# Feed-forward hidden tiles in pairs: the up bias as a matmul, one relu per bank, low parts read from PSUM

### Which function is being tuned?

```python
def ffn(x1, ...):                                   # hidden size 1024, model size 256
    w_up = dequant4bit(w_up_q, w_up_scale).T
    y1 = x1 @ w_up + b_up + x1 @ w_up_lora_a @ w_up_lora_b
    x2 = jax.nn.relu(y1)
    w_down = dequant4bit(w_down_q, w_down_scale).T
    return x2 @ w_down + b_down + x2 @ w_down_lora_a @ w_down_lora_b

x = x + attn_a(layernorm(x))      # linear attention with decay, 16 heads
x = x + ffn(layernorm(x))
x = x + attn_b(layernorm(x))      # attention by random features, rotary positions
x = x + ffn(layernorm(x))
```

### What does the change do?

The up bias becomes part of the product. The loaded table of low-rank factors gets four free rows more that hold the bias of two tiles each in a high and a low part, and one ScalarE copy keeps them as `bias_r`; a table of ones, laid behind the selection table, says which half of a bank takes which row. Two tiles of 256 tokens share a bank (four tiles of 128 tokens for "0o"), and one matmul of 512 columns (two of 256 for "0o") opens each bank with the bias. ScalarE reads a whole bank once, relu into the high part. VectorE then makes the low part in one instruction, max(PSUM, 0) minus the high part, for "0o" as well. The ring of full relu copies, the casts and GpSimd's low parts are gone. Two of the four bias matmuls of a 256-token stage are issued before the product's first tile, two ahead of tile 4.

```diff
+        def hidden_group(k, i):
+            if k == "0o":
+                return S[i][:, :].rearrange("p (m n) -> p m n", m=4), slice(4 * i, 4 * i + 4), OTH
+            return U[i][:, :].rearrange("p (m n) -> p m n", m=2), slice(2 * i, 2 * i + 2), slice(0, OWN)
+        HIDDEN_GROUPS = {"0": 4, "0o": 2, "1": 4}
+        def hidden_rest(dve, k, i):
+            ps, ms, cols_ = hidden_group(k, i)
+            dst = h_lo_oth[:, ms, :] if k == "0o" else h_lo_own[:, ms, :]
+            dve.wait_ge(s[f"h_hi{k}"], i + 1)
+            dve.scalar_tensor_tensor(out=dst, in0=ps, scalar=0.0, in1=low(h_hi[:, ms, cols_]), op0=ALU.max, op1=ALU.subtract).then_inc(s[f"h_lo{k}"], 1)
...
-            pool.tensor_scalar(sel_r[:], cst[:, C_SEL:C_ALL].unsqueeze(2).broadcast_to([P, 2 * SEL_TILES, QB]), 1.0, 0.0,
+            pool.tensor_scalar(sel_r[:], cst[:, C_SEL:C_ALL].unsqueeze(2).broadcast_to([P, 2 * SEL_TILES + ONES, QB]), 1.0, 0.0,
...
-            def others_low(m):
-                pool.wait_ge(s["relu_full0o"], m + 1)
-                pool.tensor_tensor(h_lo_oth[:, m, :], h_full[:, m % 3, 0:P], low(h_hi[:, m, OTH]), ALU.subtract).then_inc(s["h_lo0o"], 1)
...
+            act.activation(bias_r[:], low(lora_r[:, 0:BIAS_COLS]), ACT.Copy).then_inc(s["bias_r"], 1)
...
-            def hidden(k, cols_, m0=0, m1=HT):
-                n = cols_.stop - cols_.start
-                for m in range(m0, m1):
-                    bias = vec[:, V_BUP + m:V_BUP + m + 1]
-                    act.wait_ge(s[f"up_done{k}"], m + 1)
-                    if m % 2 == 0 or k == "0o":
-                        act.activation(h_hi[:, m, cols_], up_out(k, m)[:, 0:n], ACT.Relu, bias=bias)
-                    if m >= 3:
-                        act.wait_ge(s[f"h_lo{k}"], m - 2)
-                    act.activation(h_full[:, m % 3, 0:n], up_out(k, m)[:, 0:n], ACT.Relu, bias=bias).then_inc(s[f"relu_full{k}"], 1)
+            def hidden(k, i):
+                ps, ms, cols_ = hidden_group(k, i)
+                act.wait_ge(s[f"up_done{k}"], i + 1)
+                act.activation(h_hi[:, ms, cols_], ps, ACT.Relu).then_inc(s[f"h_hi{k}"], 1)
...
             def hidden_low(k):
-                cols_ = slice(0, OWN)
-                for m in range(HT):
-                    dve.wait_ge(s[f"relu_full{k}"], m + 1)
-                    if m % 2:
-                        dve.tensor_copy(h_hi[:, m, cols_], h_full[:, m % 3, :]).then_inc(s[f"h_hi{k}"], 1)
-                        dve.wait_ge(s[f"h_hi{k}"], m // 2 + 1)
-                    dve.tensor_tensor(h_lo_own[:, m, :], h_full[:, m % 3, :], low(h_hi[:, m, cols_]), ALU.subtract).then_inc(s[f"h_lo{k}"], 1)
+                for i in range(HIDDEN_GROUPS[k]):
+                    hidden_rest(dve, k, i)
...
             normalise("2", [x2[:, t, :] for t in range(2)], range(2))
+            hidden_rest(dve, "0o", 0)
             split_lo("2", KT, slice(0, OWN), features(T[1]))
...
             differ(1, 0)
+            hidden_rest(dve, "0o", 1)
             mixes(0, 0)
...
+            def up_biases(k, groups):
+                for i in groups:
+                    if k == "0o":
+                        for j in range(2):
+                            pe.matmul(S[i][:, j * OWN:(j + 1) * OWN], bias_r[:, (2 * i + j) * P:(2 * i + j + 1) * P],
+                                      ones_r.rearrange("p (m n) -> p m n", m=2)[:, :, 0:P], start=j == 0, stop=False)
+                    else:
+                        pe.matmul(U[i][:, :], bias_r[:, i * P:(i + 1) * P], ones_r, start=True, stop=False)
             def ffn_up(k, n_hi, cols_, m0=0, m1=HT):
                 if m0 == 0:
-                    feat_by_high([U[0][:, 0:n], U[1][:, 0:n]], up_hi, up_lo, [0, P], cols_, f"hi{k}", 1 if k == "1o" else KT)
+                    if k == "1":
+                        pe.wait_ge(s["bias_r"], 1)
+                    up_biases(n_hi, (0, 1))
+                    feat_by_high([up_out(n_hi, m) for m in range(2)], up_hi, up_lo, [0, P], cols_, f"hi{k}", 1 if k == "1o" else KT, first=False)
...
-                    if k == "1" and m == 2:
-                        pe.wait_ge(s["o_lo"], 3)
...
-                    if m >= 4:
-                        pe.wait_ge(s[f"relu_full{n_hi}"], m - 1 if k == "1o" and m >= 6 else m - 3)
+                    if n_hi != "0o" and m == 4:
+                        up_biases(n_hi, (2, 3))
...
-                        pe.wait_ge(s[f"h_lo{k}"], m + 1)
+                        pe.wait_ge(s[f"h_lo{k}"], m // (4 if k == "0o" else 2) + 1)
...
-            pe.wait_ge(s["relu_full0"], HT)
...
-            pe.wait_ge(s["relu_full0o"], 4)
```

More of the change, by code:

```diff
@@ L54 @@
 SEL_TILES = KT + HT
-C_ALL = C_SEL + 2 * SEL_TILES
+C_ONES = C_SEL + 2 * SEL_TILES
+ONES = 2 * OWN // QB
+C_ALL = C_ONES + ONES
 C2_COS, C2_SIN, C2_BLOCK_E = 0, OWN, 2 * OWN
@@ L75 @@
 DS_HALF = DN_SCALES // 2
+R_BIAS = LK + 8
+BIAS_COLS = HT // 2 * P
 WB = 2 * (D + P) + P
@@ L117, in shape_constants @@
     c[R_DS + DS_HALF:R_DS + 2 * DS_HALF, C_LOW + 1] = -1
+    c[R_BIAS + 2:R_BIAS + 4, C_LOW] = -1
+    for j in range(2):
+        c[[R_BIAS + j, R_BIAS + 2 + j], C_ONES + j * ONES // 2:C_ONES + (j + 1) * ONES // 2] = 1
     for i in range(UP_SCALES):
@@ L166, in hybrid_block @@
         dn_f, dn_hi, dn_lo = sb("dn_f", [P, HT, D]), sb("dn_hi", [P, HT, D], F32R), sb("dn_lo", [P, HT, D], F32R)
-        sel_r = sb("sel_r", [P, 2 * SEL_TILES, QB], F32R)
+        sel_r = sb("sel_r", [P, 2 * SEL_TILES + ONES, QB], F32R)
+        ones_r = sel_r[:, 2 * SEL_TILES:, :].rearrange("p b q -> p (b q)")
+        bias_r = sb("bias_r", [P, BIAS_COLS], F32R)
         def carve(tensor, *shapes):
@@ L210, in hybrid_block @@
         h_hi = sb("h_hi", [P, HT, NQ], F32R)
-        x2, h_full, xres, v_b = carve(sb("after", [P, HT * NQ]), (3, D), (3, OWN), (2, D), (2, P))
+        x2, xres, v_b = carve(sb("after", [P, HT * NQ]), (3, D), (2, D), (2, P))
         rope, = carve(qT[:].rearrange("p g n -> p (g n)"), (2, OWN))
@@ L225, in hybrid_block @@
         for n in ("ident_in table_in x_in0 x_in1 x_in2 qkv_in0 qkv_in1 vec_in row_in lora_in up_in dn_in out_in wb_in wo_in table2_in moved_in0 moved_in1 "
-                  "y_out0 y_out1 lora_hi lora_lo sel_r slopes_neg exps_small exps decay_ready qkv_hi qkv_lo "
+                  "y_out0 y_out1 lora_hi lora_lo bias_r sel_r slopes_neg exps_small exps decay_ready qkv_hi qkv_lo "
                   "out_hi out_lo wb_hi wb_lo wo_hi wo_lo scale_ps ab_ps scaled dequantised up_hi up_lo dn_hi dn_lo v_zero r_block "
@@ L236, in hybrid_block @@
         for k in ("0", "0o", "1"):
-            for n in "up_done relu_full h_hi h_lo down_done".split():
+            for n in "up_done h_hi h_lo down_done".split():
                 s[n + k] = ctx.enter_context(nc.semaphore(n + k))
@@ L312, in hybrid_block @@
         OTH_FIRST, OTH_EARLY = 5, 6
-        OTH_MOVED = 4
         OTH = slice(OWN, NQ)
         def up_out(k, m):
-            return S[m % 2] if k == "0o" and m >= 4 else U[m % 4]
+            if k == "0o":
+                return S[m // 4][:, m % 4 * P:(m % 4 + 1) * P]
+            return U[m // 2][:, m % 2 * OWN:(m % 2 + 1) * OWN]
+        def hidden_group(k, i):
[8 more added lines that the diff above has]
+            dve.scalar_tensor_tensor(out=dst, in0=ps, scalar=0.0, in1=low(h_hi[:, ms, cols_]), op0=ALU.max, op1=ALU.subtract).then_inc(s[f"h_lo{k}"], 1)
         def pv_out(sl, g):
@@ L450, in _ @@
             pool.tensor_tensor(wo_lo[:], wo_f[:], low(wo_hi[:]), ALU.subtract).then_inc(s["wo_lo"], 1)
-            def others_low(m):
-                pool.wait_ge(s["relu_full0o"], m + 1)
-                pool.tensor_tensor(h_lo_oth[:, m, :], h_full[:, m % 3, 0:P], low(h_hi[:, m, OTH]), ALU.subtract).then_inc(s["h_lo0o"], 1)
-            for m in range(OTH_EARLY):
-                others_low(m)
             for f in range(2):
@@ L475, in pair_sum @@
                 pool.tensor_tensor(pair[:, 0], pair[:, 0], pair[:, 1], ALU.add).then_inc(s["prod_pair"], 1)
-            others_low(6)
-            others_low(7)
             pool.wait_ge(s["phase_ready"], 2)
@@ L608, in _ @@
             attended(3)
-            def hidden(k, cols_, m0=0, m1=HT):
-                n = cols_.stop - cols_.start
-                for m in range(m0, m1):
-                    bias = vec[:, V_BUP + m:V_BUP + m + 1]
-                    act.wait_ge(s[f"up_done{k}"], m + 1)
-                    if m % 2 == 0 or k == "0o":
-                        act.activation(h_hi[:, m, cols_], up_out(k, m)[:, 0:n], ACT.Relu, bias=bias)
-                    if m >= 3:
-                        act.wait_ge(s[f"h_lo{k}"], m - 2)
-                    act.activation(h_full[:, m % 3, 0:n], up_out(k, m)[:, 0:n], ACT.Relu, bias=bias).then_inc(s[f"relu_full{k}"], 1)
-                    if k == "0" and m == 1:
-                        weights_high(7)
-            hidden("0", slice(0, OWN))
+            def hidden(k, i):
+                ps, ms, cols_ = hidden_group(k, i)
```

(39 more changed lines are left out.)

### What did one profiled run look like?

One profiled execution on the slowest core, in us unless ns is written; L12 is line 12 of the kernel. 1 busy time (PEld: TensorE's weight loads), 2 busy tenths in 40 slices (PEclk: granted clock), 3 DMA queues, 4 the chain that ended last, 5 costly groups with the idle time before them and its releaser, 6 DMA issues.

```text
span 125.3 us, 2190 instructions; the slowest of 8 cores (122.2 to 125.3 us)
## 1 busy us (share of the span) xinstructions
PE 104.4 (83%) x822; PEld 86.9 (69%) x822; DVE 86.3 (69%) x192; ACT 65.2 (52%) x154; POOL 60.2 (48%) x58
## 2 busy tenths in 40 slices
PE   1903699999979998799549999999957799989991
PEld 1202498797435765399538998999947688979990
DVE  0049772787999779976999556548999973847511
ACT  4004398999942475586234047536980545139300
POOL 6001960491855999797990045260988740000000
PEclk9995558999999999999975699999999999999999
DMA  2999999950000210000000001000000000000011
GB/s 54 215 269 303 311 200 299 351 187 8 3 0 0 30 59 0 0 0 5 0 0 0 0 7 35 5 0 0 3 0 5 3 0 0 5 0 0 0 42 42
DMA packets 2762, 7.64 MB, mean 61 GB/s; under 512 B 448, under 2 KB 1088, under 8 KB 2496
## 3 DMA queue, kind: packets, MB, share of 16 engines
q1 hardware_dynamic: 2464, 6.73, 18.5%
q10 hardware_dynamic: 288, 0.79, 2.9%
HBM read 7.12 MB, written 0.26 MB: 59 GB/s over the span
## 4 chain that ended last, share of the span: by engine, by line
PE 58%; DVE 29%; DMA 6%; issue 3%; ACT 1%; SPq 0%; DVEq 0%; ACTq 0%
PE bank L1063 8%; PE bank L1065 7%; PE bank L1064 7%; DMA xin<-x 6%; PE bank L1221 4%; DVE h_lows L902 4%; PE bank L1174 3%; PE bank L1072 3%; PE bank L1399 3%; DVE v_pad L294 3%; DVE rs_t L703 3%; PE bank L1103 2%; DVE xn L722 2%; PE bank L1078 2%; DVE h_hi L900 2%
## 5 line engine op out<-in xcount | busy, mean ns | idle before, releaser
L1063 PE MATMUL bank<-dn_hi,h_hi 128*128 128x256 f32 x40 | 12.9, 323 | 3.3 <-DVE h_lows L902 3.3
L620 ACT ACTIVATE after<-bank,vec 128x256 f32<-128x256 f32 (+1 forms) x24 | 10.0, 445 | 5.8 <-DVE h_lows L902 5.8
L1221 PE MATMUL bank<-q_heads,kT 128*128 128x512 f32 x24 | 12.1, 605 | 0.7 <-DVE attending L267 0.7
L1064 PE MATMUL bank<-dn_hi,h_lows 128*128 128x256 f32 x40 | 12.4, 309 | 0.0
L1065 PE MATMUL bank<-dn_lo,h_hi 128*128 128x256 f32 x40 | 12.3, 307 | 0.0
L1063 PEld LDWEIGHTS bank<-dn_hi,h_hi 128*128 128x128 f32 x40 | 8.7, 218 | 4.0 <-DVE h_lows L902 4.0
L902 DVE TENSOR_TENSOR h_lows<-after,h_hi 128x256 fp32r<-128x256 f32 x16 | 9.8, 632 | 2.2 <-ACT after L620 1.9
L1072 PE MATMUL bank<-cst,xn 128*128 128x128 f32 x22 | 5.2, 345 | 7.2 <-DVE xn L722 7.0
L1072 PEld LDWEIGHTS bank<-cst,xn 128*128 128x128 f32 x22 | 2.8, 163 | 11.0 <-issue 6.5
L1063 PE MATMUL bank<-xT_hi,up_hi 128*128 128x256 f32 (+1 forms) x36 | 10.1, 280 | 0.0
L1065 PE MATMUL bank<-xT_lo,up_hi 128*128 128x256 f32 (+1 forms) x36 | 10.0, 279 | 0.0
(11 more groups left out here) (204 smaller groups left out, 340.2 us busy)
## 6 DMA issues: line engine op xcount, KB each, us to landing
up_f<-up_q SPq DMA_DIRECT2D x1, 1024.0 KB, 12.3
dn_f<-dn_q SPq DMA_DIRECT2D x1, 1024.0 KB, 18.5
wb_f<-wb SPq DMA_DIRECT2D x1, 896.0 KB, 11.9
wb_f<-wqkv ACTq DMA_DIRECT2D x2, 384.0 KB, 7.4
attending<-lora SPq DMA_DIRECT2D x1, 768.0 KB, 10.3
row<-rows SPq DMA_DIRECT2D x1, 576.0 KB, 14.8
xin<-x SPq DMA_DIRECT2D x2, 256.0 KB, 6.9
cst<-table SPq DMA_DIRECT2D x1, 368.5 KB, 9.4
```

The costliest lines, as they stand in the source:

```text
L620: act.activation(h_full[:, m % 3, 0:n], up_out(k, m)[:, 0:n], ACT.Relu, bias=bias).then_inc(s[f"relu_full{k}"], 1)
L1063: pe.matmul(ps, a_hi, b_hi, start=start, stop=False)
L1064: pe.matmul(ps, a_lo, b_hi, start=False, stop=False)
L1221: pe.matmul(S[i % 2][:, :], slot_keys(kT[:, g, :], sl), q_heads[:, g, h0:h0 + nh, QSLICE[sl]], start=True, stop=True).then_inc(s["scores_r ...
```

### How long did it take before?

| what | before |
|---|---|
| median of 3 executions | 126.12 us (126.11 to 126.67) |
| profiled execution, its own time | 127.04 us |
| its span on the slowest core (core 3) | 125.3 us; the eight cores 122.2 to 125.3 us |
| busy in the span | PE 104.4 us (83%), DVE 86.3 (69%), ACT 65.2 (52%), POOL 60.2 (48%) |
| granted TensorE clock, mean by core | 0.932 to 0.986; core 3 at 0.932 |
| core 3's clock from 66 to 74 us | 0.70 |

### What did the forecast say?

VectorE, slowed beside GpSimd, was taken to bound the first stage, TensorE the last. Minus 6.0, plus 0.5, 0.7 and about 0.3, minus 0.4 gave minus 4.9, damped to minus 4.7: 121.4 us, range 119.9 to 123.0.

### Did it help?

Run time went down by 3.9%.

The changed kernel takes 121.6 us (median of 4 executions, 121.38 to 121.8) against 126.4 us of the kernel before, timed beside it (126.11 to 127.45). The ratio is 0.9605 with a 95% interval of 0.9544 to 0.9667: 4.8 us faster. In the profiled execution the eight cores span 117.7 to 120.0 us.

What follows compares the result with a forecast made beforehand.

Steps and rivals of the forecast that it cites:

- about 1.1 us is given back elsewhere: Outside the first stage: bias matmuls 0.5 and about 0.3 us, partner low part 0.7, less 0.4 for GpSimd's dropped work.
- 0.2 is taken off: Whole kernel: the summed gain of 4.9 us damped to 4.7, as other cores may gain less than the slowest.
- The 6.0 us of the first stage: First feed-forward step: low parts from PSUM end TensorE's wait and half clock; residual sum near 67.4 instead of 73.43, minus 6.0 us.
- The bias matmuls in the last stage: Last feed-forward stage, bound by TensorE: two added bias matmuls cost 0.5 us.
- The low part of the partner tiles on VectorE: Second attention: low part of the last four partner tiles, directly behind the differences on the chain, costs 0.7 us.
- its four bias matmuls: Partner stage, beside the layer norm: four added bias matmuls cost about 0.3 us.
- GpSimd's silence: Beside the second normalisation: GpSimd's partner low parts disappear, minus 0.4 us.
- The rival of the prediction: First stage: PSUM-reading operations also stretch beside GpSimd, so the wait stays; 127.4 us; chance of slower 0.03.
- 1.3 us of added work: In the rival case, all that remains of the change once the first stage keeps its wait: 1.3 us slower.

### Why was the prediction right, and where a term was off?

The prediction said 121.4 us, 4.7 under before: the low parts of the first feed-forward step stop colliding with GpSimd, which is worth 6.0 us, about 1.1 us is given back elsewhere, and 0.2 is taken off because other cores may gain less than core 3. The measured time is 121.6 us, 4.8 under before.

**The main cause is the operand's place.** VectorE's casts from SBUF and its subtractions with both inputs in SBUF got through only as the GpSimd operation beside them ended; a low part with one input in PSUM does not wait for it. The four low parts take 0.69 us each while GpSimd is busy, where two of half the size took 3.59 before. With the SBUF copy put back and the pairs kept, the four fill 8.01 us, each ending 0.55 us behind the end of a GpSimd operation, and the kernel takes 125.81 us. With the collision taken away in the kernel before (GpSimd's split of the second attention's weights left out), it takes 121.35 us. With single tiles read from PSUM, twice as many operations, the changed kernel takes 121.37, so the pairing brings nothing that shows in the time. Nor is it the kind of instruction: the layer norm's one-column operations are of the same kind as the new low part (SCALAR_TENSOR_TENSOR), but with both inputs in SBUF, and they still stretch to 0.50 and 0.65 us beside GpSimd.

The Trainium skill has this rule on the page "SBUF — State Buffer", section "Who interferes with whom": VectorE's second SBUF interface is shared with GpSimd and held for a whole instruction, and an instruction with two SBUF inputs contends with a GpSimd instruction that reads SBUF, one with at most one SBUF input (outside the two-port modes) does not. By that rule the change had to free the low parts, and the trace agrees: 0.69 us beside a GpSimd operation of 2.13 us.

**The 6.0 us of the first stage: right, 5.75 on core 3.** The forecast was that the down product starts at 61.3 us, 0.5 later for two bias matmuls, and the residual sum behind it at 67.4; they came at 60.96 and 67.13 (60.80 and 73.43 before), in an execution that reached this step 0.55 us earlier, so the down product started 0.71 us later. From its first matmul to the residual sum it took 6.17 us, where 12.63 had gone by before. Of these 6.46 us, TensorE's waits for the low parts made 3.3 before, and none now. The rest came with the clock: behind those waits TensorE was granted 0.50 of full speed from 64 to 70 us and started a matmul every 0.21 us; now it is granted 1.00 and starts one every 0.12. The forecast was taken from core 3, where the residual sum had come latest; on the other cores the same step gained 4.9 to 5.7. The prediction allowed 0.2 for that; over the whole kernel the eight cores gained 4.46 to 5.42 us.

**What the prediction did not see: VectorE's lighter work is worth about 1 us, and the bias matmuls spend it.** Without GpSimd's split, at full clock, the kernel before takes 7.39 us from the down product's first matmul to the residual sum, the changed kernel 6.17, with pairs and with single tiles alike. A pair of tiles costs VectorE a cast and two subtractions there, 1.00 us from one pair to the next, and the pair's six matmuls take 0.72, so TensorE is held up by 0.28 us at three of the four pairs, and by 0.40 at the first, whose low part still met GpSimd. The changed kernel saves these 1.2 us and pays 0.71 us ahead of the down product and 0.43 in the last stage for its bias matmuls. So the two times, 121.35 and 121.6 us, agree because a gain and a cost of about one microsecond cancel.

**The bias matmuls in the last stage: right, 0.43 for a forecast of 0.5.** In the changed kernel TensorE is busy there without a break, so the two bias matmuls issued ahead of tile 4 lie on the path; the two ahead of the first tile fall in a wait for ScalarE.

**The low part of the partner tiles on VectorE: the term that was mis-sized, 0.7 forecast, 0.05 measured.** In the second attention it stands between the phase differences and the first reduction, and it does take 0.68 us. But the same change takes two low parts away from GpSimd right beside those differences. The kernel before without just these two reached the first reduction 0.53 us sooner. So the stretch from the first phase to that reduction went from 4.11 to 4.16 us. The prediction had seen a slow pair of differences there (2.57 us) and GpSimd's work beside a later normalisation, and did not put the two together at this place.

**The partner stage between: forecast +0.3 for its four bias matmuls and -0.4 for GpSimd's silence, measured -0.14 together.** The path from the residual sum behind the first stage to the first operation that forms a phase went from 14.11 to 13.97 us. The two were not measured apart.

That the time agrees within 0.2 us is in part luck: on core 3, from which the terms were read, the whole gain was 5.42 us where they add up to 4.9, mainly by the 0.7 that was hardly paid, and the medians of the slowest cores differ by less, 4.8.

The rival of the prediction, PSUM operations that stretch as the SBUF ones do (127.4 us), did not come: no low part of the ten took over 0.70 us. Its 1.3 us of added work does not follow from the terms, which add up to 1.5, or to 1.1 with the 0.4 for GpSimd's silence taken off.

### What carries over to other kernels?

When a VectorE operation shows a time several times its usual one in some places only, look which GpSimd operation ends just before it does: that is a wait, though the profile counts it as busy. Reading one input straight from PSUM was worth as much here as leaving the GpSimd work out (121.6 and 121.35 us). Moving that work to a later place was not (127.91 us): it met the layer norm there, so look first at what VectorE does in the new place. And a wait of TensorE can cost more than its length when the granted clock falls behind it.

### What did the runs show of the hardware that was not expected?

- Where VectorE's casts, or its operations with two inputs in SBUF, met a busy GpSimd, one got through per GpSimd operation, however small it was: a one-column operation took 1.99 us beside GpSimd, 0.16 alone. VectorE shows no idle time for it. The one-column operations of the same layer norm with a single input did not wait: in the changed kernel they took 0.15 and 0.16 us beside a GpSimd operation of 2.13 us.
- GpSimd pays too: a half of `wb_lo`, the second attention's split weights, takes 2.13 us beside VectorE operations that read PSUM, 2.57 and 2.54 beside subtractions with two SBUF inputs.
- The granted clock after nearly the same gap of TensorE (2.36 and 2.35 us) differed from core to core: with GpSimd's split made later, core 2 went to 1.2 GHz behind it (granted 0.50), and core 3 on the same die stayed at 2.4 (1.00). What decides it these runs do not settle.
